# A hybrid layer of attention, two spectral feed-forwards and a selective scan: half a convolution moved to TensorE, small work to GpSimd, and the summed states turned before the last unit

### What does this kernel compute?

```python
x = x + attention(_layernorm(x))     # 16 heads, 64 landmarks, 6 steps of an iterative inverse
x = x + ffn(_layernorm(x))           # real(ifft(fft(x) @ w)) + bias
x = x + mamba(_layernorm(x))
x = x + ffn(_layernorm(x))

# mamba, d_in = 256, L = 256, 16 states
x_, res = split(x @ W_in)
x_conv = silu(depthwise_conv(pad(x_), conv_w) + conv_b)          # 4 taps
delta, Bm, Cm = split(x_conv @ W_x)
delta = softplus(delta @ W_dt + b_dt)
deltaA = exp(delta[..., None] * A)                               # A = -exp(A_log)
dBu = delta[..., None] * Bm[:, :, None, :] * x_conv[..., None]
state = deltaA[t] * state + dBu[t]                               # for t in 0..L-1
y[t] = sum_n(state * Cm[t])
y = (y + x_conv * D) * silu(res)
return y @ W_out
```

### What does the change do?

- The convolution's second 128 channels are computed as the first: four matmuls with the taps folded into the weights, where before one matmul and four VectorE steps (`convolve`) did it. The folded weights and the load of the taps are twice as large, and the small load of the second half's taps is gone.
- GpSimd now does delta*u (`du`), the bound on the gate of `res` (`cut_res`), and three of the diagonals: unit 1 and 2 of /0 and unit 1 of /1. VectorE and ScalarE did these.
- The last unit's drive of /1 is made on TensorE, not on VectorE.
- The sum of units 0 to 6 is copied out by ScalarE and turned back by TensorE before the last unit is there; the last unit and the skip term D*u are added unturned in the same bank. The gate then writes what the projection reads.
- The input that `proj` adds is turned with is_transpose; res is laid out channels first; three idle matmuls are gone; every engine has a new order. The decays for both batch elements at once (`decays`) and the third way of driving (`scaled`) are defined and not used here.

```diff
-        "cube": (0,) * 2 * NITER, "proj": (0, 0), "norm": (0, 3), "conv": (0, 0),
+        "cube": (0,) * 2 * NITER, "proj": (0, 0), "norm": (0, 0), "conv": (0, 0),
         "delta": (0, 0), "b": (0, 0)}
 SPARE = B - 1
 POOL_UNITS = (range(NU), range(NU - 1))
-PE_UNITS = ((1, 2, 3, 4, 5, 6), (1, 2, 3, 4, 5, 6))
+DRIVEN = ('DGGAAAAD', 'DGAAAAAA')
+MERGED = 8
...
     "PE": """
...
-        bc/0 norm/1 conv/1 x2T/1 b.0/0 duT/0 res/1 b.7/0 delta/1 bc/1 drive.1/0 b.0/1 sum.0/0 drive.2/0 duT/1
-        sum.1/0 drive.1/1 b.7/1 drive.3/0 sum.0/1 drive.2/1 drive.4/0 sum.1/1 drive.3/1 sum.2/0 drive.5/0
-        drive.4/1 sum.3/0 drive.6/0 sum.2/1 sum.4/0 drive.5/1 sum.3/1 sum.5/0 sum.4/1 drive.6/1 sum.5/1 sum.6/0
-        sum.7/0 turn_y.0/0 turn_y.1/0 sum.6/1 out/0 sum.7/1 g/0 turn_y.0/1 turn_y.1/1 out/1 g/1
+        proj/0 LT.1/1 f/0 cube.5/1 L_sums/1 L_values/1 norm/0 fold_late/0 x2T/0 conv/0 proj/1 res/0 f/1 delta/0
+        bc/0 norm/1 conv/1 x2T/1 b.0/0 duT/0 res/1 delta/1 bc/1 drive.1/0 b.7/0 b.0/1 sum.0/0 duT/1 drive.2/0
+        skip/1 sum.1/0 drive.1/1 drive.3/0 sum.0/1 drive.2/1 sum.2/0 drive.4/0 drive.3/1 sum.3/0 drive.5/0
+        sum.1/1 drive.4/1 drive.6/0 sum.2/1 drive.5/1 sum.4/0 sum.5/0 sum.3/1 drive.6/1 sum.6/0 sum.4/1 skip/0
+        sum.5/1 turn_y/0 drive.7/1 sum.7/0 sum.6/1 out/0 turn_y/1 sum.7/1 g/0 out/1 g/1
...
     "ACT": """
...
+        v_gate/0 x2T/0 proj/1 res/0 res_gate/0 stats/1 delta/0 soft/0 norm/1 bc/0 decay.0/0 diag.3/0 conv/1
+        x2T/1 v_gate/1 res/1 decay.1/0 res_gate/1 delta/1 duT/0 bc/1 soft/1 decay.2/0 diag.2/1 decay.0/1
+        diag.4/0 decay.1/1 duT/1 diag.3/1 decay.3/0 decay.2/1 decay.3/1 decay.4/0 decay.5/0 diag.5/0 diag.4/1
+        diag.6/0 diag.5/1 decay.4/1 decay.6/0 decay.5/1 decay.7/0 diag.6/1 diag.7/1 decay.6/1 yT/0 decay.7/1
+        yT/1 out/0 out/1
...
     "POOL": """
...
+        K_sum/0 K_sum/1 mamba_weights/0 landmarks/0 G.0/0 G.0/1 landmarks/1 G.1/0 G.1/1 G.2/0 G.2/1 G.3/0 G.3/1
+        G.4/0 pickers/0 G.5/0 G.4/1 G.5/1 ffn1/0 cut_res/0 diag.1/0 diag.2/0 du/0 cut_res/1 diag.1/1 ffn1/1
+        scan.0/0 du/1 scan.1/0 scan.0/1 scan.2/0 scan.1/1 scan.3/0 scan.2/1 scan.4/0 scan.3/1 scan.5/0 scan.4/1
+        scan.6/0 scan.5/1 scan.7/0 scan.6/1
...
     "DVE": """
...
+        L_values/0 S.5/1 proj/0 ffn1/0 stats/0 cube.5/1 norm/0 L_sums/1 L_values/1 cut_v/0 proj/1 u/0 ffn1/1
+        stats/1 norm/1 delta/0 soft/0 sres/0 bc/0 cut_v/1 drive.0/0 u/1 scan.0/0 sres/1 delta/1 bc/1 soft/1
+        scan.1/0 drive.0/1 scan.0/1 scan.2/0 scan.1/1 scan.3/0 scan.2/1 scan.4/0 scan.3/1 scan.5/0 scan.4/1
+        scan.6/0 scan.5/1 drive.7/0 scan.7/0 scan.6/1 scan.7/1 gated/0 hc.7/1 out/0 gated/1 ffn2/0 out/1 ffn2/1
...
-                             (convw_b[:, :, :], conv_w[:, :, 0:P].rearrange("k a d -> a k d").broadcast_to([P, KC, P])),
+                             (convw_b, conv_w.rearrange("k a d -> a k d").broadcast_to([P, KC, DI])),
...
-                    pe.matmul(bank(b, 2)[:, t * C:(t + 1) * C], xT[b][:, t * P:(t + 1) * P], ident,
+                    pe.matmul(bank(b, 2)[:, t * C:(t + 1) * C], xT[b][:, t * P:(t + 1) * P], ident, is_transpose=True,
...
-                pe.matmul(bank(b, 0)[:, 0:KC - 1 + T], win[:, P:DI], xpT[b][:, :], start=True, stop=True
-                          ).then_inc(S["v1_ps"], 1)
-                for k in range(KC):
-                    mm = pe.matmul(bank(b, 2)[:, 0:T], wconv[:, k, :], xpT[b][:, k:k + T],
-                                   start=(k == 0), stop=(k == KC - 1))
-                mm.then_inc(S["conv_ps"], 1)
+                for e in range(DT):
+                    for k in range(KC):
+                        mm = pe.matmul(bank(b, 2 - 2 * e)[:, 0:T], wconv[:, k, e * P:(e + 1) * P], xpT[b][:, k:k + T],
+                                       start=(k == 0), stop=(k == KC - 1))
+                    mm.then_inc(S["conv_ps"], 1)
 
             def residual(b, _):
                 pe.wait_ge(S["m_xT_ready"], b + 1)
                 pe.wait_ge(S["x2_ready"], b + 1)
-                for t in range(TT):
-                    mm = pe.matmul(bank(b, 3)[:, t * DI:(t + 1) * DI],
-                                   xpT[b][:, KC - 1 + t * P:KC - 1 + (t + 1) * P], win[:, DI:2 * DI],
-                                   start=True, stop=True)
+                for d in range(DT):
+                    mm = pe.matmul(bank(b, 3)[:, d * T:(d + 1) * T], win[:, DI + d * P:DI + (d + 1) * P],
+                                   xpT[b][:, KC - 1:KC - 1 + T], start=True, stop=True)
...
-                pe.wait_ge(S["conv1_ready"], b + 1)
-                keep_busy(bank(b, 0), IDLE["delta"][b])
...
-                pe.wait_ge(E["diag_ready"][b], among(PE_UNITS[b], k) + 1)
+                way = DRIVEN[b][k]
+                if way == "G":
+                    pe.wait_ge(E["gdiag_ready"][b], among(b, "G", k) + 1)
+                else:
+                    pe.wait_ge(E["diag_ready"][b], among(b, "AS", k) + 1)
...
-                        if k not in POOL_UNITS[b]:
-                            pe.wait_ge(E["last_hc"][b], NQ * d + n + 1)
-                        mm = sum_rows(b, k, d, n, k == 0 and d == 0 and n == 0,
-                                      k == NU - 1 and d == DT - 1 and n == NQ - 1)
-                if k == 0:
-
+                        if k == NU - 1:
+                            if k not in POOL_UNITS[b]:
+                                pe.wait_ge(E["last_hc"][b], NQ * d + n + 1)
+                            mm = pe.matmul(bank(b, 1)[:, d * T:(d + 1) * T], ident, hc[b][:, k % 2, d, n, :],
+                                           start=False, stop=(d == DT - 1 and n == NQ - 1))
+                            continue
+                        for t in range(TT):
+                            mm = pe.matmul(bank(b, 0)[:, t * DI + d * P:t * DI + (d + 1) * P],
+                                           hc[b][:, k % 2, d, n, t * P:(t + 1) * P], ident, is_transpose=True,
+                                           start=(k == 0 and d == 0 and n == 0 and t == 0),
+                                           stop=(k == NU - 2 and d == DT - 1 and n == NQ - 1 and t == TT - 1))
+                mm.then_inc(E["sum_ps"][b], 1)
+
+            def skip_u(b, _):
+
+                last = [j for j in range(NU) if DRIVEN[b][j] == "D"]
+                if last:
+                    pe.wait_ge(E["dBu_ready"][b], last[-1] + 1)
+                else:
+                    pe.wait_ge(S["bc_hi"], 2 * b + 2)
+                pe.wait_ge(I["wconv_ready"], 1)
+                for d in range(DT):
+                    pe.matmul(bank(b, 1)[:, d * T:(d + 1) * T], ddiag[:, d, :], u[b][:, d, :],
+                              start=(d == 0), stop=False)
+
+            def turn_y(b, _):
+
+                pe.wait_ge(S["yT_part_ready"], b + 1)
+                for t in range(TT):
+                    for d in range(DT):
+                        pe.matmul(bank(b, 1)[:, d * T + t * P:d * T + (t + 1) * P],
+                                  yT_part[b][:, t, d * P:(d + 1) * P], ident, is_transpose=True,
+                                  start=False, stop=False)
+
+            def project_out(b, _):
+                pe.wait_ge(S["yT_part_ready"], b + 1)
+                for t in range(TT):
+                    pe.matmul(bank(b, 0)[:, t * C:(t + 1) * C], x2T[b][:, t * P:(t + 1) * P], ident, is_transpose=True,
+                              start=(t == 0), stop=False)
+                for d in range(DT):
+                    pe.wait_ge(S["ym_ready"], DT * b + d + 1)
                     for t in range(TT):
-                        for d in range(DT):
-                            mm = pe.matmul(bank(b, 0)[:, t * DI + d * P:t * DI + (d + 1) * P],
-                                           u[b][:, d, t * P:(t + 1) * P], ddiag[:, d, :], start=False, stop=False)
-                mm.then_inc(E["sum_ps"][b], 1)
-
-            def turn_y(b, t):
-
-                pe.wait_ge(S["ymT_ready"], TT * b + t + 1)
-                for d in range(DT):
-                    mm = pe.transpose(bank(b, 3 - t)[:, d * P:(d + 1) * P],
-                                      ymT[b][:, t, d * P:(d + 1) * P], ident)
-                mm.then_inc(S["ymT_ps"], 1)
-
-            def project_out(b, _):
-                for t in range(TT):
-                    pe.matmul(bank(b, 1)[:, t * C:(t + 1) * C], x2T[b][:, t * P:(t + 1) * P], ident,
-                              start=(t == 0), stop=False)
-                for t in range(TT):
-                    pe.wait_ge(S["ym_ready"], TT * b + t + 1)
-                    for d in range(DT):
-                        mm = pe.matmul(bank(b, 1)[:, t * C:(t + 1) * C], ym[b][:, d, t * P:(t + 1) * P], wout[:, d, :],
+                        mm = pe.matmul(bank(b, 0)[:, t * C:(t + 1) * C], ym[b][:, d, t * P:(t + 1) * P], wout[:, d, :],
                                        start=False, stop=(d == DT - 1 and t == TT - 1))
                 mm.then_inc(S["out_ps"], 1)
...
```

(116 more changed lines are left out.)

121 lines of the change are left out of this document (62 added, 59 removed).

### What does the profiler show before the change?

How to read it: one execution, slowest core, us unless ns; L and a number is a source line. 1 busy time by engine, 2 the same in 40 slices (tenths; PEclk the granted TensorE clock), 3 DMA queues, 4 the chain that set the end, 5 groups by cost and what they waited for, 6 DMA issues and landing times.

```text
span 148.5 us, 3951 instructions; the slowest of 8 cores (147.8 to 148.7 us)
## 1 busy us (share of the span) xinstructions
PE 135.4 (91%) x1601; PEld 110.7 (75%) x1601; DVE 121.2 (82%) x213; ACT 92.1 (62%) x231; POOL 61.6 (42%) x57
## 2 busy tenths in 40 slices
PE   6899999999999999999998857966999999987991
PEld 2497876889979798778777545855798889975890
DVE  1659999477479984798878898999996999999973
ACT  3345894156225177055477999799999999941021
POOL 8000562027472470810000000606798899998000
PEclk9999999999999999999999999999999999999999
DMA  5784600000000000000000061026824652100011
GB/s 99 152 227 102 105 11 0 4 2 4 4 4 0 4 4 0 4 4 0 4 0 0 4 166 48 2 69 117 229 50 111 169 105 72 12 0 0 0 35 35
DMA packets 8049, 7.29 MB, mean 49 GB/s; under 512 B 2496, under 2 KB 5728, under 8 KB 8032
## 3 DMA queue, kind: packets, MB, share of 16 engines
q1 hardware_dynamic: 7888, 6.99, 20.5%
q10 hardware_dynamic: 144, 0.07, 0.3%
HBM read 6.76 MB, written 0.29 MB: 47 GB/s over the span
## 4 chain that ended last, share of the span: by engine, by line
PE 65%; DVE 13%; POOL 9%; ACT 7%; issue 4%; DVEq 0%; POOLq 0%
PE PS L505 18%; POOL arena L1075 9%; PE PS L661 8%; PE PS L683 5%; PE PS L397 3%; DVE arena L1352 3%; PE PS L542 3%; PE PS L458 3%; PE PS L468 3%; PE PS L548 3%; PE PS L390 2%; ACT arena L961 2%; DVE spe L1268 2%; PE PS L487 1%; PE PS L627 1%
## 5 line engine op out<-in xcount | busy, mean ns | idle before, releaser
L1075 POOL TENSOR_TENSOR arena<-arena,c_ring 128x1024 f32<-128x1024 f32 x15 | 35.2, 2362 | 32.5 <-DVE arena L1352 30.7
L1352 DVE TENSOR_TENSOR_SCAN arena<-arena,PS 128x1024 f32<-128x1024 f32 x16 | 35.9, 2277 | 1.6 <-PE PS L661 1.5
L505 PEld LDWEIGHTS PS<-work 64*64 64x64 f32 x832 | 27.2, 133 | 4.7 <-issue 4.0
L505 PE MATMUL PS<-work 64*64 64x72 f32 x832 | 29.1, 224 | 0.1
L961 ACT ACTIVATE arena<-delta,negA 128x255 f32<-128x255 f32 x64 | 26.4, 498 | 0.0
L1060 POOL TENSOR_TENSOR work<-work 128x576 f32<-128x576 f32 (+1 forms) x12 | 14.7, 1228 | 25.9 <-DVE work L1185 23.5
L661 PE MATMUL PS<-arena 128*128 128x256 f32 x96 | 22.9, 385 | 1.6 <-DVE arena L1352 1.6
L661 PEld LDWEIGHTS PS<-arena 128*128 128x128 f32 x96 | 17.3, 190 | 4.6 <-issue 2.5
L683 PE MATMUL PS<-tb,arena 128*128 128x128 f32 x128 | 16.6, 276 | 0.7 <-POOL arena L1075 0.7
L797 ACT ACTIVATE work<-work 128x576 f32<-128x576 f32 (+1 forms) x12 | 7.2, 609 | 15.4 <-DVE work L1193 13.5
L683 PEld LDWEIGHTS PS<-tb,arena 128*128 128x128 f32 x128 | 14.2, 140 | 2.8 <-POOL arena L1075 1.7
(11 more groups left out here) (185 smaller groups left out, 234.9 us busy)
## 6 DMA issues: line engine op xcount, KB each, us to landing
c_ring<-c_dram SPq DMA_DIRECT2D x16, 256.0 KB, 5.9
df<-in_dft SPq DMA_DIRECT2D x1, 320.0 KB, 4.2
xin<-in_L_attn_a_x SPq DMA_DIRECT2D x2, 128.0 KB, 2.5
win<-in_L_attn_b_W_in SPq DMA_DIRECT2D x1, 256.0 KB, 6.5
convw_b<-in_L_attn_b_conv_w SPq DMA_DIRECT2D x1, 256.0 KB, 7.0
xT<-in_xT SPq DMA_DIRECT2D x2, 128.0 KB, 4.1
out_x<-m_xn SPq DMA_DIRECT2D x2, 128.0 KB, 1.9
wqkv<-in_L_attn_a_W_attn SPq DMA_DIRECT2D x1, 192.0 KB, 4.5
```

Of the source, the lines that this page charges most:

```text
L505: mm = pe.matmul(pairs(b)[h, q, c0:ZC], lhs[b][h, q, 0:NL], rhs[b][h, q, c0:ZC], start=True, stop=True)
L1075: pool.tensor_tensor(hc[b][:, k % 2].rearrange("p d n t -> p d (n t)"), hst[b][:, k % 2].rearrange("p d n t -> p d (n t)"), c_ring[b][:, k ...
L1352: dve.tensor_tensor_scan(flat(hst[b][:, k % 2]), flat(dA[b][:, k % 2]), flat(driven(b)), 0.0, ALU.mult, ALU.add).then_inc(E["h_ready"][b], 1)
```

### How fast was the old version?

| what | value |
|---|---|
| median of 3 runs | 151.65 us (151.48 to 152.65) |
| the profiled execution's own time | 151.84 us |
| its span, slowest core | 148.7 us (core 3; all cores 147.8 to 148.7) |
| granted TensorE clock, cores | 0.997 to 1.000 |
| TensorE matmul busy | 135.4 us, 91% |
| VectorE busy | 121.2 us, 82% |
| ScalarE busy | 92.1 us, 62% |
| GpSimd busy | 61.6 us, 42% |
| chain that ended last | PE 65%, DVE 13%, POOL 9%, ACT 7%, issue 4% |

### What did the forecast say?

The prediction took a chain alternating between engines as the bound, with PE, ACT (up to 118 us) and then POOL full. +0.6 - 1.2 - 0.1 - 1.3 + 0.3 - 0.3 = -2.0 gave 149.65, set to 149.8 us; 148.0 to 151.8 in 8 of 10 cases.

### Did it help?

The edit cost 4.4% of the run time.

The change makes the kernel slower: 158.25 us (158.06 to 158.97, 4 runs) against 151.56 us (151.12 to 152.65), a ratio of 1.0439 with a 95% interval of 1.0375 to 1.0503, or 6.7 us. The forecast was 149.8 us.

What follows compares the result with a forecast made beforehand.

Steps and rivals of the forecast that it cites:

- The strongest way to a slower kernel: Three diagonals and delta*u on POOL delay the first products; second stream 1.2 us later, 152.45 us; slower by over 1%: 0.13.
- The second stream: Around 94 us DVE loses the bound of res and delta*u; the second stream was let start 1.2 us earlier.
- the bound of delta: On DVE around 94 us: from 2.21 us to near 0.5 us, as GpSimd's first product comes later.
- The convolution: Eight passes become sixteen, 1.1 us more on the path to u: +0.6 us for /0, nothing for /1.
- The end: Turn, copy and two handovers leave the path, about 1.3 us; the untransposed last sum costs some 0.3 us more.
- The turn of 0.44 us: At the end, the turn (given as 0.45 us) was to leave the path with a copy and two handovers.
- The untransposed last sums: At the end, the last sum (1.28 us), no longer transposed, was to cost some 0.3 us more.
- The last drive: PE loses a row of B and pays one more 2 us drive; DVE's 1.23 us drive goes: -0.1 us.
- delta*u and the bound of res on GpSimd: Around 94 us both leave DVE; delta*u on POOL was estimated at 1.2 us.

### Why was the prediction wrong?

The kernel became 6.7 us slower (158.25 against 151.56 us), where 149.8 us was forecast. No single part makes up all of it. The largest one shown is SyncE's new order of the reads of C (the DMAs that bring GpSimd the rows that it multiplies by), where a read that must wait for its buffer stands ahead of reads that need not: put alone into the kernel before, it took that from 151.3 to 155.5 us, about 60% of the loss, with GpSimd without work for 4.2 us ahead of one product. The second is TensorE's clock, lost in waits: with SyncE's order and the three idle matmuls put back the kernel took 155.96 us, and 18 matmuls on zeros in TensorE's gaps brought it to 154.39 us. The costs overlap. With SyncE's order put back alone the changed kernel took 156.7 us, only 1.6 us less, because then a core with a clock of 0.965 (155.0 us) set the time, where one with full clock (0.995 or more) took 150.7 us.

Point by point:

- **The reads of C and the clock were in no term of the sum.** This is the step that failed most. The forecast priced what VectorE, GpSimd and TensorE execute, and passed over the two lines of SyncE's list and over the three idle matmuls, though both are part of the change (the diff ahead leaves SyncE's list out). The strongest way to a slower kernel, too, was put down to GpSimd's diagonals, which would delay its first products (152.45 us), not to these. That part of it did occur: on core 0 the first product came at 97.8 us, where it came at 93.6 us before, behind the diagonal of /1.
- **The second stream was to start 1.2 us earlier; it started later.** On a core with full clock, with SyncE's order and the three idle matmuls put back, the second scan of /0 started at 101.2 us, against 99.0 us before. The forecast was right that the bound of delta falls from 2.2 to about 0.5 us (0.43), and wrong in what it left out: the product that no longer stretched it stretched the next VectorE steps, one from 0.48 to 2.46 us and one from 0.28 to 0.78 us. With the 18 matmuls in the gaps, GpSimd's product was then put ahead of its diagonal: the scan started at 99.8 us and the cores with full clock had a median of 149.6 us for 151.3. So the place of one diagonal in GpSimd's list cost 1.7 us on such cores.
- **The convolution was to cost 0.6 us.** The mechanism was right, the size was not. Put alone into the kernel before, it made u of /1 come 1.3 us later, counted from the norm of /0, and the kernel took 153.28 against 151.86 us (ratio 1.0089, 1.0056 to 1.0122), in part by a late step on three cores that the changed kernel does not have. For /0 it cost 0.85 us. For /1 the forecast held that it costs nothing, as VectorE was in the way; VectorE idled there 2.6 us instead, and 0.5 us came on top.
- **The end was to be 1.0 us shorter (-1.3 and +0.3).** It became longer. From the end of GpSimd's last product to the end of the kernel it took 11.7 us before (137.0 to 148.7), and 12.6 us (139.0 to 151.6) on a core with full clock, with SyncE's order and the idle matmuls put back and 18 more in the gaps. TensorE was busy for 38.8 of the 39 us up to 148 us there, so what TensorE executes counted. The turn of 0.44 us did not leave the chain; it moved ahead of the last sum. Behind that sum the chain lost 0.7 us (3.2 to 2.5 us), not 1.3. The untransposed last sums took 1.73 us each, where in the chain before they had taken 1.28 us (/1) and 1.11 us (/0): 1.1 us more, where 0.3 us had been set down.
- **The last drive was to be nearly even.** It is: with its 1.73 us off TensorE and back on VectorE the cores with full clock had a median of 151.0 for 151.3 us. That run changed other places in the order as well, so 0.3 us is only roughly the price of the drive.
- **delta*u and the bound of res on GpSimd** are slower there (1.27 for 0.69 us and 1.49 for 0.43 us), but with both back on VectorE the kernel took 155.48 against 155.96 us, intervals overlapping. To take them back repaired nothing that could be measured.

VectorE and GpSimd holding each other up is in the Trainium skill, SBUF — State Buffer, "SBUF: two separate sides": the two share a pair of ports as an exclusive lock, against a GpSimd instruction that reads SBUF also for a VectorE instruction with two SBUF inputs, and the loser is blocked for the whole instruction. The trace agrees: the 2.46 us step has two SBUF inputs, started 0.2 us after the product of 2.41 us and ended 0.3 us after it. By that rule the place of the product decides which steps pay. With the product ahead of its diagonal, the bound of delta paid 1.59 us for 0.43 and the step on the B rows 0.48 us for 2.46, together 2.07 for 2.89 us; a VectorE step that reads one input from PSUM took 0.69 us beside the product, the same as without it.

That TensorE's clock falls after idling and comes back is in the Trainium skill, TensorE: Matmul & The Clock Gate, "HAM oscillation — how this bites in real kernels", which names waits for DMA as a trigger. The trace agrees that the clock falls after waits and comes back: on core 3 of the changed kernel the granted clock was 0.66 from 85 to 90 us and 1.00 in the next 5 us. Here the waits were for other engines, 0.9 to 2.0 us each, and the same drive took 3.75 us on one core and 1.97 us on another.

In the best of the runs (SyncE's order and the idle matmuls put back, 18 more in the gaps, GpSimd's product first) the ratio is 1.0133. There a core with full clock (149.5 us, core 1; core 0 before, 148.4 us) shows where its loss is, counted from the norm of /0 on both: u of /1 comes 1.5 us later, the last scan only 0.2 us later, and the end 1.3 us later. So the scan made up for most of the dearer convolution, and 1.1 us is the longer end. The device time lost 1.8 us; the rest belongs to the slowest core of each execution.

What stays open: the costs were not undone together with everything else, so their sum was not tested, and no run took the new end back alone.

### What carries over to other kernels?

Read the diff of a queue's order first: for each entry ask what it waits for, and what stands behind it that waits for nothing. A read whose buffer is free must not stand behind one whose buffer is not. Before a few idle matmuls go, or a wait is put ahead of TensorE, look at the granted clock of all cores: where TensorE waited 0.9 to 2.0 us a core could lose its clock and with it about 2 us of its span here (153.3 for 151.3 us), and with eight cores the time is that of the unluckiest. Work taken from a busy engine only gains if that engine comes last at that spot, and once TensorE is busy without a gap (38.8 of 39 us here), a pass added to it can no longer hide in a wait.

### What was not expected of the hardware?

- Whether TensorE keeps its clock over the same gap differs from core to core in one execution: with SyncE's order and the three idle matmuls put back, core 0 had 1.000 and a span of 151.1 us and core 5 0.975 and 154.0 us, though both had the same gap of 2.0 us, which ended within 0.02 us of the same moment (100.6 us).
- A broadcast read of two C rows into 128 partitions (256 KB) landed between 3.9 and 9.4 us after its issue on core 3 of the changed kernel, median 6.6 us. A read issued only when it is needed is thus a wait of 4 to 9 us.
- GpSimd's bound of a 128x512 tile took 1.49 us against 0.43 us on VectorE, 3.5 times as long, while its product of two tiles of that size took 1.27 us against 0.69, 1.8 times.
